# A two-layer MoE transformer kernel: the expert map's chain cut in two, its end and the routing of the first dense chunk moved

## The chip, the cores and the metric

The kernel runs on one core of one Trainium2 chip. The metric is the device time of one execution in microseconds (us); lower is better. A core has five engines that each work through their own list of instructions: TensorE (PE, matmuls and transposes), VectorE (DVE), ScalarE (ACT), GpSimd (POOL) and SyncE (SP, which here only issues DMAs). They wait for each other through semaphores.

## The reference, cut to what matters

Eight sequences of 256 tokens, width 128, go through two layers. Each is a "macaron": half of a feed-forward MoE, an attention, and half of the same MoE again.

```python
def moe(x):                      # x: 2048 x 128, 8 experts, 2 of them per token
    gate = x @ gate_w            # layer 1: x @ Wg.T
    w, sel = top_k(gate, 2); w = softmax(w)
    h = act(W1[e] @ x)           # swiglu in layer 0, relu in layer 1, for every expert e
    y = W2[e] @ h
    return sum over the two chosen experts of w * y

x = x + 0.5 * moe0(layernorm(x))
x = x + topk_attention(layernorm(x))     # a0: 8 heads, keeps the largest 25 of 256 scores a row
x = x + 0.5 * moe0(layernorm(x))
x = x + 0.5 * moe1(x)
x = x + cross_attention(x, source, value)  # a1: 16 heads of 64, elu, normalised q and k, layernorm
x = x + 0.5 * moe1(x)
```

(The attention of layer 1 ends with a layernorm of its own.) A token's result depends on its two experts only, so an expert needs to be run on the tokens that chose it alone.

## The kernel before

**Tiling.** The 2048 tokens are four chunks of 512, each four tiles of 128. In each of the four MoE stages one chunk is "dense" (groups D0 to D3: every expert is run on all its tokens, and the result is weighted with 0 or the gate's weight) and three chunks are "sorted" (groups S0 to S3). The program order on PE is D0, S0, a0, S1, D1, D2, S2, a1, S3, D3. All engines follow orders written out by hand: a dense group is a loop over steps j, one for half an expert, a sorted group a loop over blocks n, and functions named `pe_beside_d0(e, j)`, `dve_beside_s1(e, n)` and so on place the work of neighbouring stages between them. So while D0 runs, the routing of the three parts (chunks) p1, p2, p3 of S0 is done beside it.

**Routing of a part.** ACT normalises the part (`act_xn`, L1011), after POOL has raised the variance to -1/2 (L2284, L2286). PE transposes it (`pe_T`, L339), ACT copies it out (`act_xnT`, L1004), PE makes the gate's logits (`pe_logits`, L348), DVE takes the two largest (`dve_top2`), ACT the gate's weight by `act_th`, DVE writes the one-hot matrix O (`dve_choice`, L1539), PE ranks the tokens within each expert by matmuls of O (`pe_rank_part`, L356 to L360), DVE turns the ranks into rows of a table (`dve_place_part`, posu, L1590), and POOL scatters the part's normalised rows to these rows of the DRAM table xsc, eight indirect DMAs a part (L2304).

**The map.** A sorted group has 20 blocks: 12 of 256 rows and 8 of 128. How many blocks an expert gets is known only when all three parts are counted. `place_end_steps` (L1598 to L1713) is a generator of 34 small steps of DVE (one or a few instructions each), each waiting for the one before it. It makes emap (the expert of each block, L1665), then rmap (the first row of each block, L1680), then delta (L1681 to L1689) and, for each token, the row posg where its expert's output will stand (L1696 to L1713). `some(steps, n)` issues n of these steps. In D0 four a step from j = 8 on and six from j = 14; in D2 the same from j = 9; in a0 at units 60, 61 and 62; in a1 between the accumulates of the last pairs.

**Start of a sorted group.** SP (`sync_blocks`, L2468) waits for emap, loads it into registers, waits for rmap and loads that, and issues four loads of experts' weights (ws, L2452: 450 KB each in layer 0, 321 KB in layer 1), and then, after all scatters have landed, four loads of x rows (xb, L2463). In S3 the x and the weight loads alternate, x first. PE transposes a block's rows (L422), ACT copies them out (L1053), then come the first layer (L434) and the second (L447); DVE multiplies and writes the output (L1758, L1761, L1767). Experts' outputs go to DRAM, and POOL gathers them by posg (L2320) much later, when the group is done.

**The dense expert.** First layer L391, ACT's two activations (L1036, L1038), DVE's clip and product (L1725, L1728, written to hb), second layer L403, DVE's weighted add into x (L1740).

**a0.** 64 units a of one sequence and one head each, on 256 queries in two tiles. DVE searches each row's largest scores with MAX8 and MATCH_REPLACE8 (L1910, L1912; `TK`, ten instructions a unit), and issues one step of `a0_steps` ahead of each. Then POOL makes the mask and applies it (`any_select`, L1940 and L1946), except for the last unit, where DVE does it. PE needs the masked scores for the product with the values. `dve_a0_nrm` (L1919, L1922) divides by the row sum. Counts of the parts of S1 finish at unit 58.

## Time and profile before

| | us |
|---|---|
| median of three runs | 1023.37 |
| their range | 1020.9 to 1025.99 |
| the profiled execution | 1017.63 |
| its span, first to last instruction | 1015.7 |
| PE busy | 921.1 (91%) |
| DVE busy | 784.4 (77%) |
| ACT busy | 566.3 (56%) |
| POOL busy | 461.4 (45%) |

The profiled execution is 5.7 us shorter than the median. In the rows below, a line begins with the start and the length in us; L with a number is the line of the kernel above; a bracket at the end says how long the engine had been idle and which instruction or DMA ended the idle time. "x4" is a row that groups four instructions of one form. The mean granted clock of TensorE over the span was 0.82 of full speed.

### The profile page before, as it was taken

How to read it: one execution, taken by the hardware profiler on the slowest of the kernel's cores; microseconds unless marked ns; L12 is line 12 of the kernel's file. 1: busy time of each engine (PE TensorE's matmuls, PEld its weight loads, DVE VectorE, ACT ScalarE, POOL GpSimd, SP SyncE). 2: the span in 40 equal slices, each digit the busy share in tenths (PEclk: the TensorE clock that was granted, in tenths of full speed). 3: DMA queues.
4: the chain of work that ended last, by engine and by line, in shares of the span. 5: the costliest groups of instructions: out<-in, count | busy, mean ns of one | idle time of the engine just before them, and what ended most of it. 6: DMA issues, size and time to landing. Idle time of an engine off the chain costs nothing.

```text
span 1015.7 us, 17822 instructions
## 1 busy us (share of the span) xinstructions
PE 921.1 (91%) x4996; PEld 703.2 (69%) x4996; DVE 784.4 (77%) x3201; ACT 566.3 (56%) x1329; POOL 461.4 (45%) x538
## 2 busy tenths in 40 slices
PE   4989978999999898985999999989999999999992
PEld 2658856777777776764896567865666767667972
DVE  5874899999999999999355887346788787777343
ACT  3527754455555545532575463777666767663640
POOL 1630169898667857866001765003612041043044
PEclk9989965555555555555799999999999999999997
DMA  9965603000330000002577323640100000005852
GB/s 313 311 209 175 188 27 143 14 14 14 74 33 8 14 1 4 14 5 92 175 225 229 101 69 118 202 142 26 41 4 1 2 22 1 2 22 173 251 164 69
DMA packets 65184, 93.67 MB, mean 92 GB/s; under 512 B 12336, under 2 KB 43200, under 8 KB 64960
## 3 DMA queue, kind: packets, MB, share of 16 engines
q1 hardware_dynamic: 47424, 71.55, 23.1%
q0 software_dynamic: 6144, 12.60, 4.2%
q10 hardware_dynamic: 11520, 8.39, 2.6%
q8 instruction: 42, 0.69, 0.3%
q14 instruction: 54, 0.44, 0.1%
HBM read 69.94 MB, written 28.86 MB: 97 GB/s over the span
## 4 chain that ended last, share of the span: by engine, by line
PE 45%; DVE 26%; POOL 3%; issue 3%; ACT 2%; DMA 2%; SPq 1%; POOLq 0%; ACTq 0%; DVEq 0%
PE bank L831 11%; DVE vb L1910 10%; DVE sg L1912 9%; PE bank L816 5%; PE bank L434 5%; PE bank L391 3%; PE bank L447 3%; PE bank L806 3%; PE bank L800 3%; PE bank L403 2%; POOL yg L2320 2%; PE bank L581 2%; DMA xb<-xsc 2%; PE bank L422 1%; PE bank L550 1%
## 5 line engine op out<-in xcount | busy, mean ns | idle before, releaser
L2320 POOL DMA_INDIRECT yg<-ys,posg x96 | 95.9, 999 | 127.1 <-issue 65.4
L1910 DVE MAX8 vb<-sg 128x8 f32<-128x256 f32 x384 | 143.2, 411 | 0.0
L1940 POOL TENSOR_SCALAR vb<-sS,vb 128x256 f32<-128x256 f32 x126 | 116.4, 935 | 56.0 <-DVE vb L1910 54.6
L2304 POOL DMA_INDIRECT xsc<-xnS,posu x96 | 97.1, 1012 | 42.3 <-issue 21.9
L581 PEld LDWEIGHTS bank<-kn,qn 128*128 128x128 f32 x512 | 110.3, 316 | 1.5 <-ACT qn L1196 1.5
L1190 ACT ACTIVATE hb<-sS,negm 128x256 f32<-128x256 f32 x128 | 57.9, 502 | 94.5 <-POOL negm L2336 93.1
L581 PE MATMUL bank<-kn,qn 128*128 128x17 f32 x512 | 104.9, 345 | 1.0 <-ACT qn L1196 1.0
L1912 DVE MATCH_REPLACE8 sg<-vb,sg 128x256 f32<-128x256 f32 x256 | 102.5, 406 | 0.0
L434 PE MATMUL bank<-xbT,ws 128*128 128x256 f32 (+1 forms) x480 | 100.7, 347 | 0.6 <-DVE hbM L1761 0.5
L1946 POOL TENSOR_TENSOR hb<-vb,hb 128x512 f32<-128x512 f32 x63 | 80.2, 1274 | 33.5 <-ACT hb L1190 24.6
L391 PE MATMUL bank<-xnT,ws 128*128 128x512 f32 x192 | 92.5, 610 | 0.8 <-ACT xnT L1004 0.8
L434 PEld LDWEIGHTS bank<-xbT,ws 128*128 128x128 f32 x480 | 77.7, 197 | 7.9 <-issue 1.8
L2068 DVE SCALAR_TENSOR_TENSOR zacc<-bank,rden,zacc 128x128 f32<-128x128 f32 x256 | 79.8, 346 | 3.9
L567 PE MATMUL bank<-pk,hb 128*128 128x128 f32 x256 | 67.2, 415 | 16.5 <-POOL hb L1946 16.5
L403 PEld LDWEIGHTS bank<-ws,hb 128*128 128x128 f32 x512 | 63.2, 196 | 19.9 <-issue 18.8
L550 PE MATMUL bank<-zacc,exb 16*128 16x256 f32 x244 | 70.6, 673 | 5.2 <-ACT sS L1178 5.2
L567 PEld LDWEIGHTS bank<-pk,hb 128*128 128x128 f32 x256 | 48.3, 217 | 38.1 <-POOL hb L1946 25.9
L831 PEld LDWEIGHTS bank<-VO,sS 128*128 128x128 f32 x512 | 60.9, 191 | 19.2 <-ACT hb L1302 9.6
L831 PEld LDWEIGHTS bank<-VO,hb 128*128 128x128 f32 x512 | 60.6, 191 | 19.0 <-issue 10.9
L447 PE MATMUL bank<-ws,hbM 128*128 128x128 f32 x512 | 70.2, 275 | 2.0 <-DVE ysb L1767 2.0
L447 PEld LDWEIGHTS bank<-ws,hbM 128*128 128x128 f32 x512 | 66.9, 192 | 6.7 <-DVE hbM L1761 2.7
L403 PE MATMUL bank<-ws,hb 128*128 128x128 f32 x512 | 64.0, 280 | 5.6 <-DVE x L1740 5.6
(245 smaller groups left out, 1921.6 us busy)
## 6 DMA issues: line engine op xcount, KB each, us to landing
ws<-tab_m SPq DMA_DIRECT2D x48, 450.0 KB, 4.4
ws<-tab_m SPq DMA_DIRECT2D x56, 321.0 KB, 3.9
xsc<-qn SPq DMA_DIRECT2D x3, 2048.0 KB, 15.5
xb<-xsc SPq DMA_DIRECT2D x48, 128.0 KB, 4.2
ys<-ysb ACTq DMA_DIRECT2D x48, 128.0 KB, 3.4
pk<-packed SPq DMA_DIRECT2D x1, 3209.0 KB, 10.8
...
```

Of the source, the lines that this page charges most:

```text
L391: i = e.matmul(u.hid(j, s)[:, :], w[:, f:f + P], xnT[:, chunk(u.c)], start=True, stop=True)
L403: i = e.matmul(bank[2 + x_ % 2][:, t * P:t * P + P], hbD[:, (2 * x_ + a) % 4 * CN + t * P:(2 * x_ + a) % 4 * CN + t * P + P], ws[(u.w0 + x ...
L434: i = e.matmul(g.hid(b, s, a)[:, 0:width(n)], w[:, f:f + P], xbT[b % 2][:, 0:width(n)], start=True, stop=True)
L447: i = e.matmul(bank[2 + b % 2][:, t * P:t * P + P], hbM[:, half(b)][:, a * width(n) + t * P:a * width(n) + t * P + P], ws[(g.w0 + n) % SLO ...
L567: i = e.transpose(bank[6 + a % 2][:, n * P:n * P + P], pS[:, q:q + P], cst("ident"))
L581: i = e.matmul(bank[2 + g][:, h * W:h * W + W], pT[:, q:q + P], V0[p][:, (t * H0 + h) * W:(t * H0 + h + 1) * W], start=t == 0, stop=t == 1)
L831: i = e.matmul(bank[n % 2][:, j * W1:j * W1 + W1], AT[g % 2][:, a:a + P], VO[:, (2 * h + t) * W1:(2 * h + t + 1) * W1], start=t == 0, stop ...
L1910: e.max(m8s[:, m:m + 8], s).then_inc(A["tk"], 1)
L1912: e.match_replace(wk[:, n * S:n * S + S], m8s[:, m:m + 8], s, -3.0e38).then_inc(A["tk"], 1)
L1940: i = e.tensor_scalar(msk[:, n * S:n * S + S], sS[:, s:s + S], m[:, n, TOPK - 1:TOPK], None, ALU.is_ge)
L2304: e.indirect_dma_start(xsc[:, :], at(posu[g.p], t, k), xnS[:, g.tile(t)], None).then_inc(s_sc, 16)
L2320: e.indirect_dma_start(yg[:, y:y + D], None, ys[:, :], at(posg[g.p], g.order[t], k)).then_inc(s_g[t % GY], 16)
```

## The change

`place_end_steps` becomes two generators. `map_steps` ends with rmap; `posg_steps` waits for rmap (M.map at 2i + 2) and makes delta and posg. Their arithmetic is the same.

In D0 the routing of p2 and p3 stands half an expert (one j) later on PE, ACT and DVE, except that ACT's `act_xn(p3)` moves from j = 3 to j = 2. On PE the transposes of p2 now stand behind the rank of p1. The map of S0 is issued five steps a j from j = 9 on, where it was four from j = 8.

posg is made beside the group's own blocks: four steps a block from n = 0 in S0, two from n = 0 in S1, three from n = 11 in S2, two from n = 3 in S3. The map of S1 is issued five steps in unit 62 and five in unit 63 of a0, and the rest after the last unit's mask, ahead of `dve_a0_nrm`. The map of S2 is issued five steps a j from j = 9 of D2. The map of S3 stays beside the last pairs of a1. POOL's and SP's orders don't change. Apart from the diff below, `map_steps` and `posg_steps` hold the code of the old function. Line numbers after are one lower up to about L1680 and seven to fifteen higher behind (L1910 becomes L1918).

```diff
@@ pe_beside_d0
-            elif j == 2:
-                e.wait_ge(R["lg"], p1.q + 1)
-                pe_T(e, p2)
             elif j == 3:
                 pe_rank_part(e, p1)
+                pe_T(e, p2)
+            elif j == 4:
                 pe_logits(e, p2)
-            elif j == 4:
+            elif j == 5:
                 e.wait_ge(R["lg"], p2.q + 1)
                 pe_T(e, p3)
-            elif j == 5:
+            elif j == 6:
                 e.wait_ge(M["off"], p1.nth)
                 pe_rank_part(e, p2)
                 pe_logits(e, p3)
-            elif j == 7:
+            elif j == 8:
                 e.wait_ge(M["off"], p2.nth)
                 pe_rank_part(e, p3)
@@ act_beside_d0
             elif j == 2:
                 act_th(e, p1)
+                act_xn(e, p3)
+            elif j == 3:
                 act_xnT(e, p2)
-            elif j == 3:
-                act_xn(e, p3)
-            elif j == 4:
+            elif j == 5:
                 act_th(e, p2)
                 act_xnT(e, p3)
-            elif j == 6:
+            elif j == 7:
                 act_th(e, p3)
@@ the two generators
-        def place_end_steps(e, g):
+        def map_steps(e, g):
...
             e.tensor_scalar(rmap[g.p][:, :], bsum[:, :], float(P), None, ALU.mult).then_inc(M["map"], 1)
+
+        def posg_steps(e, g):
...
+            e.wait_ge(M["map"], 2 * g.i + 2)
             e.scalar_tensor_tensor(out=delta[:, 0:E], in0=base[:, 0:E], scalar=-float(BS), in1=first, op0=ALU.mult,
                                    op1=ALU.add).then_inc(place, 1)
@@ dve_beside_d0
             elif j == 3:
                 dve_place_part(e, p1)
-                dve_top2(e, p2)
             elif j == 4:
                 dve_comb(e, D0)
+                dve_top2(e, p2)
+            elif j == 5:
                 dve_choice(e, p2)
-            elif j == 5:
+            elif j == 6:
                 dve_place_part(e, p2)
                 dve_top2(e, p3)
-            elif j == 6:
+            elif j == 7:
                 dve_choice(e, p3)
-            elif j == 7:
+            elif j == 8:
                 dve_place_part(e, p3)
...
-            if j >= 8:
-                some(ends0, 4 if j < 14 else 6)
+            if j >= 9:
+                some(map0, 5)
@@ dve_beside_s0
+            some(posg0, 4)
@@ a0_steps
-            elif a - 2 in RANK_A0 and RANK_A0[a - 2] == 2:
-                yield from itertools.islice(ends1, 12)
-            elif a - 3 in RANK_A0 and RANK_A0[a - 3] == 2:
-                yield from itertools.islice(ends1, 13)
-            elif a - 4 in RANK_A0 and RANK_A0[a - 4] == 2:
-                yield from ends1
+            elif a >= 8 * B - 2:
+                yield from itertools.islice(map1, 5)
@@ dve_a0
             any_select(e, 8 * B - 1)
+            for _ in map1:
+                pass
             dve_a0_nrm(e, B - 1, 1)
@@ dve_beside_s1
+            some(posg1, 2)
@@ dve_beside_d2
             if j >= 9:
-                some(ends2, 4 if j < 14 else 6)
+                some(map2, 5)
@@ dve_beside_s2
+            if n >= 11:
+                some(posg2, 3)
@@ dve_beside_s3
+            if n >= 3:
+                some(posg3, 2)
@@ the order of the groups on DVE
-            some(ends2, PLACES)
```

**The orders.** PE in D0, from the first layer of the second expert on, before. `bank4` to `bank7` hold first layers, `bank2` and `bank3` second layers, `ws0` to `ws7` the experts' weights:

```order
L391 MATMUL bank4<-xnT,ws1 128x512
L391 MATMUL bank5<-xnT,ws1 128x512
L339 MATMUL bank1<-pk0,xnS 128x128 x4
L391 MATMUL bank6<-xnT,ws1 128x512
L391 MATMUL bank7<-xnT,ws1 128x512
L403 MATMUL bank2<-ws0,hb 128x128 x8
L356 MATMUL bank0<-O,upto 128x32
L358 MATMUL bank0<-O,ones16 128x24
L358 MATMUL bank0<-O,ones16 128x16
L358 MATMUL bank0<-O,ones16 128x8
L360 MATMUL bank0<-O,ones16 128x8 x4
L348 MATMUL bank1<-pk0,xnT 128x8 x4
```

and after:

```order
L391 MATMUL bank4<-xnT,ws1 128x512
L391 MATMUL bank5<-xnT,ws1 128x512
L391 MATMUL bank6<-xnT,ws1 128x512
L391 MATMUL bank7<-xnT,ws1 128x512
L403 MATMUL bank2<-ws0,hb 128x128 x8
L356 MATMUL bank0<-O,upto 128x32
L358 MATMUL bank0<-O,ones16 128x24
L358 MATMUL bank0<-O,ones16 128x16
L358 MATMUL bank0<-O,ones16 128x8
L360 MATMUL bank0<-O,ones16 128x8 x4
L339 MATMUL bank1<-pk0,xnS 128x128 x4
L391 MATMUL bank4<-xnT,ws2 128x512
```

The transposes of part 2 (L339) stood in the middle of an expert's first layer, two rows above the second half, and stand behind the rank of part 1 (L356 to L360) now.

ACT in D0 at the same place, before. L1011 is a part's xn, four tiles; L1036 and L1038 are a first layer's two activations; L1017 is `act_th`:

```order
L1036 ACTIVATE sgM<-bank4,b1p 128x512
L1038 ACTIVATE vbM<-bank5,b1p 128x512
L1017 ACTIVATE th<-dif 128x4
L1004 ACTIVATE xnT<-bank1 128x512
L1036 ACTIVATE sgM<-bank6,b1p 128x512
L1038 ACTIVATE vbM<-bank7,b1p 128x512
L1011 ACTIVATE xnS<-x,rstdM3 128x128 x4
L1036 ACTIVATE sgM<-bank4,b1p 128x512
L1038 ACTIVATE vbM<-bank5,b1p 128x512
```

and after:

```order
L1035 ACTIVATE sgM<-bank4,b1p 128x512
L1037 ACTIVATE vbM<-bank5,b1p 128x512
L1016 ACTIVATE th<-dif 128x4
L1010 ACTIVATE xnS<-x,rstdM3 128x128 x4
L1035 ACTIVATE sgM<-bank6,b1p 128x512
L1037 ACTIVATE vbM<-bank7,b1p 128x512
L1003 ACTIVATE xnT<-bank1 128x512
L1035 ACTIVATE sgM<-bank4,b1p 128x512
L1037 ACTIVATE vbM<-bank5,b1p 128x512
```

The xn of part 3 (with `rstdM3`) stood behind the pair of `bank6` and stands ahead of it now.

DVE at the end of a0, before. L1910 and L1912 are the last unit's search, L1940 and L1946 its mask, L1919 and L1922 the division, L1758 the first block of S1:

```order
L1912 MATCH_REPLACE sg<-vb,sg 128x256 x2
L1910 MAX vb<-sg 128x8 x2
L1940 TENSOR_SCALAR vb<-sS,vb 128x256 x2
L1946 TENSOR_TENSOR hb<-vb,hb 128x512
L1919 RECIPROCAL rden<-bank3 128x8
L1922 TENSOR_TENSOR s2b<-bank3,rden 128x128
L1758 TENSOR_SCALAR vbM<-vbM 128x512
L1761 SCALAR_TENSOR_TENSOR hbM<-sgM,vbM 128x512
```

and after, where rmap of S1 is written by L1679 and the division has become L1927 and L1930:

```order
L1659 TENSOR_TENSOR posk<-beyond,neg2 128x96
L1660 TENSOR_TENSOR posk<-beyond,step 128x64
L1664 TENSOR_SCALAR emap1<-em 128x20
L1667 TENSOR_REDUCE bsum<-posk 128x20
L1670 SCALAR_TENSOR_TENSOR bsum<-jrow,bsum 128x12
L1671 SCALAR_TENSOR_TENSOR bsum<-jrow,neg2,bsum 128x8
L1675 SCALAR_TENSOR_TENSOR bsum<-em,bsum 128x20
L1679 TENSOR_SCALAR rmap1<-bsum 128x20
L1927 RECIPROCAL rden<-bank3 128x8
L1930 TENSOR_TENSOR s2b<-bank3,rden 128x128
```

Before, the division followed the mask, and rmap (L1680) stood some 40 rows above, in unit 62. After, eighteen instructions of the map stand between the mask (L1954, eleven rows above the first row shown) and the division.

## Rows read from the trace of the kernel before

**Rows 1.** The page, part 1: busy time, share of the span, instructions of TensorE.

```profile
PE 921.1 (91%) x4996; PEld 703.2 (69%) x4996; DVE 784.4 (77%) x3201; ACT 566.3 (56%) x1329; POOL 461.4 (45%) x538
```

**Rows 2.** Chain of waits in a0: start, us, engine, group, line.

```profile
329.74 1.30 DVE vb L1910 x4
...
334.72 1.30 DVE vb L1910 x4
```

**Rows 3.** Timeline of PE in D0: start, us, line, operation, tiles, [idle before <-releaser].

```profile
24.15 0.63 PE L339 MATMUL bank<-pk,xnS 128*128 128x128 f32 x4 [2.73 <-issue]
```

**Rows 4.** Timeline of DVE in D0.

```profile
26.91 0.19 DVE L1539 TENSOR_TENSOR O<-eq 128x32 bf16<-128x32 f32 x1
...
62.16 0.19 DVE L1680 TENSOR_SCALAR rmap<-bsum 128x20 int32<-128x20 f32 x1
```

**Rows 5.** Timeline of ACT in D0.

```profile
26.53 0.69 ACT L1036 ACTIVATE sgM<-bank,b1p 128x512 f32<-128x512 f32 x1 [0.76 <-PE bank L391]
...
27.69 1.64 ACT L1011 ACTIVATE xnS<-x,rstdM 128x128 f32<-128x128 f32 x4
```

**Rows 6.** Timeline of POOL in D0.

```profile
26.60 0.23 POOL L2286 TENSOR_TENSOR rstdM<-mvM,rstdM 128x4 f32<-128x4 f32 x1
...
61.41 0.96 POOL L2304 DMA_INDIRECT xsc<-xnS,posu  x1 [0.30 <-issue]
```

**Rows 7.** Timeline of SP's DMA queue at D0's end.

```profile
66.12 2.64 SPq L2463 DMA_DIRECT2D xb<-xsc  x4
```

**Rows 8.** Timeline of PE at D0's end and S0's start.

```profile
68.50 3.75 PE L403 MATMUL bank<-ws,hb 128*128 128x128 f32 x16 [3.93 <-DVE x L1740]
72.56 0.69 PE L422 MATMUL bank<-pk,xb 128*128 128x128 f32 x2 [0.30 <-DMA xb<-xsc]
```

**Rows 9.** Timeline of DVE at a0's end.

```profile
453.01 0.14 DVE L1605 TENSOR_TENSOR nb<-offs 128x8 f32<-128x8 f32 x1
...
455.30 1.14 DVE L1620 TENSOR_TENSOR low<-lower,pairs 128x64 f32<-128x64 f32 x1
...
475.63 0.18 DVE L1919 RECIPROCAL rden<-bank 128x8 f32<-128x8 f32 x1
...
482.06 0.69 DVE L1946 TENSOR_TENSOR hb<-vb,hb 128x512 f32<-128x512 f32 x1
```

**Rows 10.** Timeline of POOL at a0's end.

```profile
455.09 1.27 POOL L1946 TENSOR_TENSOR hb<-vb,hb 128x512 f32<-128x512 f32 x1
...
481.99 0.96 POOL L2304 DMA_INDIRECT xsc<-xnS,posu  x1 [0.30 <-issue]
```

**Rows 11.** Timeline of SP's DMA queue at a0's end.

```profile
484.36 1.89 SPq L2463 DMA_DIRECT2D xb<-xsc  x4
```

**Rows 12.** Timeline of PE at a0's end and S1's start.

```profile
488.48 0.64 PE L422 MATMUL bank<-pk,xb 128*128 128x128 f32 x2
...
490.14 3.62 PE L434 MATMUL bank<-xbT,ws 128*128 128x256 f32 x8
...
493.86 1.89 PE L434 MATMUL bank<-xbT,ws 128*128 128x256 f32 x8
```

**Rows 13.** Timeline of DVE at D2's end.

```profile
621.64 0.21 DVE L1642 TENSOR_REDUCE sbase<-low 128x8 f32<-128x64 f32 x1
...
622.79 1.12 DVE L1740 SCALAR_TENSOR_TENSOR x<-bank,comb,x 128x128 f32<-128x128 f32 x4
...
625.15 0.18 DVE L1680 TENSOR_SCALAR rmap<-bsum 128x20 int32<-128x20 f32 x1
...
625.96 0.43 DVE L1696 TENSOR_TENSOR posk<-eq,delta 128x96 f32<-128x96 f32 x2
```

**Rows 14.** Timeline of PE at S2's start.

```profile
634.82 0.41 PE L422 MATMUL bank<-pk,xb 128*128 128x128 f32 x2 [1.19 <-DMA xb<-xsc]
```

**Rows 15.** Timeline of PE at a1's end and S3's start.

```profile
928.34 1.13 PE L831 MATMUL bank<-VO,sS 128*128 128x129 f32 x8 [0.37 <-DVE zacc L2068]
929.76 1.13 PE L831 MATMUL bank<-VO,sS 128*128 128x129 f32 x8 [0.29 <-DVE zacc L2068]
```

More of the change, by code:

```diff
@@ L1680, in place_end_steps @@
             e.tensor_scalar(rmap[g.p][:, :], bsum[:, :], float(P), None, ALU.mult).then_inc(M["map"], 1)
+        def posg_steps(e, g):
+            done = g.place0 + 3 * PLACE_PART
+            place = M["place"]
+            first = offs[:, 0:E]
+            b8, s8 = bigs[:, 0:E], sbase[:, 0:E]
+            e.wait_ge(M["map"], 2 * g.i + 2)
             e.scalar_tensor_tensor(out=delta[:, 0:E], in0=base[:, 0:E], scalar=-float(BS), in1=first, op0=ALU.mult,
@@ L1946, in any_select, with dve_beside_s0 @@
             e.tensor_tensor(pS[:, q], msk[:, :], eS[:, q], ALU.mult).then_inc(A["p"], 1)
-        def dve_beside_s0(e, n):
+        def dve_beside_s0(e, n, posg0):
             if n == 0:
@@ L1997, in dve_a0 @@
         def dve_a0(e):
-            ends1 = place_end_steps(e, S1)
+            map1 = map_steps(e, S1)
             for a in range(8 * B):
-                beside = a0_steps(e, a, ends1)
+                beside = a0_steps(e, a, map1)
                 if a >= LEAD:
@@ L2165, in dve_a1_step, with dve_beside_s1 @@
                 dve_stats(e, S3.parts[2])
-        def dve_beside_s1(e, n):
+        def dve_beside_s1(e, n, posg1):
+            some(posg1, 2)
             if n == 2:
@@ L2220, in dve_beside_d2, with dve_beside_s2 @@
             if j >= 9:
[L2221 to L2223 removed]
+                some(map2, 5)
+        def dve_beside_s2(e, n, posg2):
+            if n >= 11:
+                some(posg2, 3)
             if 1 <= n < FB + 3:
@@ L2231, in dve_beside_s2, with dve_beside_s3 @@
                 dve_a1_step(e, n - NBLK)
-        def dve_beside_s3(e, n):
+        def dve_beside_s3(e, n, posg3):
+            if n >= 3:
+                some(posg3, 2)
             if n == 0:
@@ L2260, in vector_program @@
             dve_stats(e, S0.parts[0])
-            ends0 = place_end_steps(e, S0)
-            dve_dense(e, D0, lambda e, j: dve_beside_d0(e, j, ends0))
-            dve_blocks(e, S0, dve_beside_s0)
+            map0 = map_steps(e, S0)
+            dve_dense(e, D0, lambda e, j: dve_beside_d0(e, j, map0))
+            posg0 = posg_steps(e, S0)
+            dve_blocks(e, S0, lambda e, n: dve_beside_s0(e, n, posg0))
             dve_a0(e)
-            dve_blocks(e, S1, dve_beside_s1)
+            posg1 = posg_steps(e, S1)
+            dve_blocks(e, S1, lambda e, n: dve_beside_s1(e, n, posg1))
             dve_dense(e, D1, dve_beside_d1)
-            ends2 = place_end_steps(e, S2)
-            dve_dense(e, D2, lambda e, j: dve_beside_d2(e, j, ends2))
-            some(ends2, PLACES)
-            dve_blocks(e, S2, dve_beside_s2)
-            ends = place_end_steps(e, S3)
+            map2 = map_steps(e, S2)
+            dve_dense(e, D2, lambda e, j: dve_beside_d2(e, j, map2))
+            posg2 = posg_steps(e, S2)
+            dve_blocks(e, S2, lambda e, n: dve_beside_s2(e, n, posg2))
+            ends = map_steps(e, S3)
             for p in range(-1, PAIRS):
@@ L2275, in vector_program @@
                 pass
-            dve_blocks(e, S3, dve_beside_s3)
+            posg3 = posg_steps(e, S3)
+            dve_blocks(e, S3, lambda e, n: dve_beside_s3(e, n, posg3))
             dve_dense(e, D3, dve_beside_d3)
```

7 lines of the change are left out of this document (3 added, 4 removed).

## Prediction

> **What bounds the kernel now.** I read first the page's busy shares: TensorE (PE) is busy 921.1 of 1015.7 us [rows 1], so most stages end when PE ends. Then the chain of waits. Inside the first attention (a0) it holds nothing but DVE instructions; the pieces at 329.74 and 334.72 are the same place of two neighbouring units, and 4.98 us apart [rows 2]. So DVE sets a0, 64 units of 4.98 us, and PE sets the rest, except at the joints. A joint is where a sorted group starts: its first transpose T(0) needs the first x rows, and these need the map (emap, rmap), SP's register loads, four weight loads and four x loads. The change touches nothing but what stands around five joints, so I read the timelines of PE, ACT, POOL, DVE and SP around each, and asked which wait ends last there. Nothing but the joints can move much: the number of instructions is the same, and in the blocks DVE is not full.
>
> **D0's routing, half an expert later.** Before, PE stands 2.73 us ahead of the transposes of part 2 [rows 3], since ACT's xn of part 2 is late. After, these transposes come one step on, behind the rank of part 1, so this gap goes. But the rank of part 1 needs O of part 1, which DVE writes at 26.91 plus 0.19, that is 27.1 [rows 4]; PE, without its gap, is there at about 24.7 and waits 2.4 us. The order rows of ACT show the other cost: xn of part 3 now stands ahead of a pair of the dense layer's activations. It needs POOL's rstd, ready at 26.60 + 0.23 = 26.83 [rows 6], takes 1.64 us and so ends at about 28.5, and the pair that began at 26.53 [rows 5] begins 1.9 us later. From this pair come hb, DVE's next steps, and posu of part 1, with which POOL's scatters begin. Down the line I find three more short waits of PE, each because a rank or logits now stands one step behind a thing that was finished for free before: estimates of 0.7, 0.55 and 0.8 us. The sum is 2.4 + 0.7 + 0.55 + 0.8 - 2.73 = +1.7; placing each instruction by hand on the timeline gives +1.25 for the second layer at the 46th us. I take **+1.45 us**, between them.
> That reaches the end of D0 through the map: DVE makes it in the same steps 9 to 13, so rmap goes from 62.16 [rows 4] to about 63.6. From rmap's end (62.35) to T(0) (72.56) are 10.2 us [rows 4, 8]: SP's registers, weights, then x at 66.12 [rows 7], landing 6.4 us later. T(0) waits on that DMA by 0.30, and so follows rmap one for one. Dense work has slack there: PE waited 3.93 us ahead of the last second layer [rows 8], half of which was the posg steps that now move into S0. So moving posg out of D0 buys nothing at T(0): what it shortens was not last. The scatters end at 61.41 + 0.96 = 62.37 [rows 6], 3.8 us before the first x load; 1.9 later still does no harm. Bounds: 0 (the waits overlap with the gap) to +2.5 (they add up, and the pair's 1.9 as well).
>
> **posg0 in S0's, posg1 in S1's, posg3 in S3's blocks.** Twelve small steps each, the largest a pair of products that takes 0.43 us at 625.96 [rows 13]. They lie in the DVE's pauses beside blocks that PE sets; without this cover they would cost 3 to 4 us a group (my estimate from their twelve lengths). The gathers that read posg come far later. Taken at 0.
>
> **a0's end.** Units 60 to 62 go from 453.01 to 475.63, 22.6 us [rows 9], where three units alone take 3 x 4.98 = 14.9: 7.7 us are the map's and posg's 34 small steps. After, ten of the map's 22 steps stay, in units 62 and 63 (about 1.4 us), and twelve stand behind the last unit's mask. The mask ends at 482.06 + 0.69 = 482.75 before [rows 9]; after, at 482.75 - 7.7 + 1.4 = 476.5. The twelve steps are 18 instructions. S2's rows give them without a search between: from 621.64 to 625.15 + 0.18 are 3.7 us, less 1.03 for the add at 622.79 [rows 13], and 0.4 for three more: 3.1 us. So rmap is ready at 479.6, not at 466.4.
> Before, rmap was early. The four x loads went at 484.36, behind the last scatter (481.99 + 0.96) [rows 10, 11], with the weights long there, and T(0) came at 488.48, when PE had done the last attention products, not waiting [rows 12]. The order rows show what is new: rmap stands right before the recip of the last unit. After, the attention tail is done at about 482, and the chain from the map is last. It takes the 10.2 us of S0 (same weight size, weights ahead of x in one queue): 479.6 + 10.2 = 489.8, against 488.48 is **+1.3 us**. With S2's 9.5 us (625.33 to 634.82 [rows 13, 14]) and rmap 0.5 earlier it is +0.1; with a DVE stall as below, up to +3.0. The 6.3 us that DVE saves are eaten by the wait for weights and x.
> Two of the small steps met POOL's mask work before: the product at 455.30 took 1.14 us, while POOL's of 1.27 us ran from 455.09 [rows 9, 10]; two larger products take 0.43 together at 625.96 [rows 13], about 0.2 each. The Trainium skill, Advanced Engine Details and Errata, Mode Summary, says that VectorE's second SBUF port is shared with GpSimd, so that the two block each other. By that rule a product of the ten that stay could stall by 0.9 us again, and those behind the mask could not, as POOL has only scatters then.
>
> **D2, five steps for four.** rmap, at 625.15, moves up by some 0.6 us, and SP, which had emap earlier, is quicker by up to 0.4. PE waited 1.19 us for x at T(0) [rows 14], which is all that there is to win: **-1.0** (-1.2 to -0.4).
>
> **posg2 in S2's last nine blocks.** These are short blocks of PE, and DVE has the keys of the next attention beside them. Three steps of up to 0.8 us ahead of an expert's output: 0 to +1.0, by that length; I take **+0.4**.
>
> **S3.** Before, posg's steps between the last accumulates held PE 0.37 and 0.29 us at 928.34 and 929.76, and T(0) followed [rows 15]. Without them this is gone, and T(0) moves up by 1 to 1.6 us, until the first weights are the last: **-0.9** (-1.6 to -0.3).
>
> **Sum.** 1.45 + 1.3 - 1.0 + 0.4 - 0.9 = +1.25 us. On the profiled execution's own 1017.63 us (span 1015.7 and what lies around it) this is 1018.9; that execution lies 5.7 below the median of 1023.37, so the median goes to **1024.6**. A measurement tells no less than about 0.5%, 5.1 us, from no change.
>
> **Rivals.**
> A, faster: a0's whole cut arrives. If x lands soon after the attention tail, at 482.2 where I say 489.8, S1 starts 6.3 us earlier: 1.25 - 1.3 - 6.3 = -6.3, time 1017.0. For it: before, x landed 4.1 us after its issue (484.36 to 488.48 [rows 11, 12]). Against: there the weights had been issued 16 us before; here they stand right in front, as in S0. Chance 0.12.
> B, D0's gap is really won: PE's 2.73 goes and no new wait comes, since the timing by hand of O and xn is too dark. rmap moves with PE: -2.7 for +1.45, sum -2.9, time 1020.5. Against it is the row of O at 26.91. Chance 0.14.
> C, slower: PE's clock. T(0) at S0 and S1 finds PE at the lower of its two levels: the first eight matmuls of a block's first layer take 3.62 us at 490.14 and 1.89 at 493.86 [rows 12]. After, PE idles 7 us ahead of S1's T(0), not at all before; if the clock comes back one block later at S0 and at S1, that is 1.7 each, and with two DVE stalls of 0.9 at the map: 1.25 + 3.4 + 1.8 = +6.5, time 1029.8. It decides from the point where the return falls after the second block's first layer. Against: at 488 the clock was already low, so there is little left to lose. Chance 0.12.
> The Trainium skill, TensorE: Matmul & The Clock Gate, What's actually happening, has the clock follow how busy PE was of late, in windows that run on by themselves; by that rule the return need not move with T(0), and steps.
> D, the parts cancel or hide: 0 to -2, all in the noise, time 1022.4. Chance 0.10. My forecast, 1023.5 to 1027, has 0.52.
>
> **Numbers.** Faster by over 0.5% is A, 0.12; slower is C, 0.12; the rest 0.76. The range 1018 to 1030 leaves out A's larger half and what lies above C, under 0.2; the bounds of the five terms add to -2.7 and +5.8, 1020.7 to 1029.2, and lie inside.
>
> **What would show it.** D0: PE's gap at 24.15 gone and one of about 2.4 ahead of the first rank; rmap at 63.6, T(0) at 74.0. a0: last mask ends near 476.5, rmap near 479.6, T(0) of S1 waiting for a DMA of x near 489.8. S2: T(0) waits 0.2 or nothing. S3: no idle before the last products. Wrong if rmap in D0 is earlier than 62, if S1's T(0) comes before 487, or if the clock is low for a second block of S0 or S1.

## The result, and the profile after

| | before | after |
|---|---|---|
| median, 20 runs each | 1021.37 us | 1026.49 us |
| range | 1016.01 to 1026.96 | 1020.98 to 1033.38 |
| profiled execution | 1017.63 (span 1015.7) | 1027.72 (span 1025.7) |
| ratio, 95% interval | | 1.0051 (1.0032 to 1.0070) |

The changed kernel is slower by 0.51%, 5.1 us between the medians. It lies in the range 1018 to 1030 and 1.9 us above the forecast of 1024.6. The forecast of +1.25 us was under the 0.5% that I took a measurement to tell; with 20 runs the loss can be told, and it is just at that line. The two spans differ by 10 us, since the profiled execution of before was a short one of its kind (17 of its 20 runs were longer) and that of after one on the long side (13 of 20 were shorter). So nothing below rests on one pair of traces: each stretch is compared over the traces of all fourteen kernels.

The page of after differs from [rows 1] in little but the idle time: PE is busy 3.5 us more in 10 us more span.

```profile
PE 924.6 (90%) x4996; PEld 706.0 (69%) x4996; DVE 785.5 (77%) x3201; ACT 566.4 (55%) x1329; POOL 458.9 (45%) x538
```

**D0.** PE's timeline of after; it answers to [rows 3]. The 2.73 us gap at the transposes (L339) is gone, and four waits are new: for O of part 1 (L1538), for part 2's copy, and twice ahead of a rank (L356).

```profile
28.39 0.19 PE L356 MATMUL bank<-O,upto 128*128 128x32 bf16 x1 [1.55 <-DVE O L1538]
...
31.43 1.06 PE L348 MATMUL bank<-pk,xnT 128*128 128x8 f32 x8 [0.47 <-ACT xnT L1003]
...
38.64 0.18 PE L356 MATMUL bank<-O,upto 128*128 128x32 bf16 x1 [0.39 <-issue]
...
46.19 0.18 PE L356 MATMUL bank<-O,upto 128*128 128x32 bf16 x1 [0.99 <-issue]
```

ACT's timeline of after, for [rows 5]: xn of part 3 waits 3.05 us for POOL, and the pair of activations (L1035, L1037) stands behind it.

```profile
28.10 1.65 ACT L1010 ACTIVATE xnS<-x,rstdM 128x128 f32<-128x128 f32 x4 [3.05 <-POOL rstdM L2301]
29.65 0.67 ACT L1035 ACTIVATE sgM<-bank,b1p 128x512 f32<-128x512 f32 x1
```

DVE, SP and PE at the end of D0, for [rows 4, 7, 8]: rmap, the four weight and the four x loads, the last second layer, and T(0) of S0.

```profile
65.49 0.19 DVE L1679 TENSOR_SCALAR rmap<-bsum 128x20 int32<-128x20 f32 x1
```

```profile
67.33 1.93 SPq L2467 DMA_DIRECT2D ws<-tab_m  x4
69.45 2.25 SPq L2478 DMA_DIRECT2D xb<-xsc  x4
```

```profile
69.40 2.02 PE L403 MATMUL bank<-ws,hb 128*128 128x128 f32 x16 [1.86 <-DVE x L1747]
76.92 0.69 PE L422 MATMUL bank<-pk,xb 128*128 128x128 f32 x2 [5.49 <-DMA xb<-xsc]
```

The dense group is done earlier than before (its last wait fell from 3.93 to 1.86 us), and PE then stands 5.49 us for x, where it stood 0.30 before.

**a0's end.** DVE's first search of unit 60 (459.92), its mask and rmap, SP's loads, PE's T(0) in after; they answer to [rows 9, 11, 12].

```profile
459.92 0.73 DVE L1918 MAX8 vb<-sS 128x8 f32<-128x256 f32 x2
...
482.79 0.69 DVE L1954 TENSOR_TENSOR hb<-vb,hb 128x512 f32<-128x512 f32 x1
...
486.29 0.17 DVE L1679 TENSOR_SCALAR rmap<-bsum 128x20 int32<-128x20 f32 x1
```

```profile
488.36 1.92 SPq L2467 DMA_DIRECT2D ws<-tab_m  x4
490.52 2.62 SPq L2478 DMA_DIRECT2D xb<-xsc  x4
```

```profile
488.76 0.66 PE L592 MATMUL bank<-pk,s2b 128*128 128x128 f32 x2 [0.67 <-issue]
497.41 0.66 PE L422 MATMUL bank<-pk,xb 128*128 128x128 f32 x2 [8.00 <-DMA xb<-xsc]
```

The attention's tail is over at 489.4, and PE idles 8.00 us. From rmap to T(0) are 11.1 us; 10.2 had been taken.

**S2's late blocks.** DVE, POOL and PE of after. DVE's products of posg2 (L1703; they come in three pairs, of which two are shown) beside POOL's two products for the keep of a1, and the outputs (L1774) that PE waits for:

```profile
676.45 0.41 DVE L1703 TENSOR_TENSOR posk<-eq,delta 128x96 f32<-128x96 f32 x2
...
679.23 2.21 DVE L1703 TENSOR_TENSOR posk<-eq,delta 128x96 f32<-128x96 f32 x2
```

```profile
678.81 1.27 POOL L2389 TENSOR_TENSOR zacc<-xn,pk 128x512 f32<-128x512 f32 x1 [25.69 <-DVE xn L2037]
680.04 1.28 POOL L2391 TENSOR_TENSOR x<-x,pk 128x512 f32<-128x512 f32 x1
```

```profile
679.08 0.68 PE L447 MATMUL bank<-ws,hbM 128*128 128x128 f32 x4 [0.63 <-DVE ysb L1774]
...
682.17 0.68 PE L447 MATMUL bank<-ws,hbM 128*128 128x128 f32 x4 [1.42 <-DVE ysb L1774]
```

A pair of products that takes 0.41 us at 676.45 takes 2.21 us at 679.23, where POOL's run from 678.81 to 681.3. POOL's own two are 1.27 and 1.28 us long.

**S3.** T(0) comes 4.55 us behind rmap where it came 5.75 behind it, but PE then waits for x of the third block, which it did not before:

```profile
942.04 0.44 PE L422 MATMUL bank<-pk,xb 128*128 128x128 f32 x2 [0.75 <-DMA xb<-xsc]
```

**The stretches of all kernels.** Microseconds from the traces. "T(0)" is the first L422 of the group (as after's 76.92 and 497.41 above). "a0" runs from the first division (L1919) to the end of the last mask, "from unit 60" from the first search of unit 60 to the same end. "S2" runs from its T(0) to the first product with the values of a1, "D1, D2" from D1's first second layer (L403) to T(0) of S2, "S3" from its T(0) to D3's first second layer.

| kernel | rmap, S0 | T(0), S0 | a0 | from unit 60 | mask to T(0), S1 | rmap to T(0), S1 | D1, D2 | S2 | rmap to T(0), S3 | S3 |
|---|---|---|---|---|---|---|---|---|---|---|
| before | 62.16 | 72.56 | 314.3 | 29.7 | 5.7 | 22.2 | 83.9 | 58.8 | 5.75 | 41.65 |
| after | 65.49 | 76.92 | 310.9 | 23.6 | 13.9 | 11.1 | 83.3 | 61.1 | 4.55 | 42.80 |
| D0's edit alone (e1) | 64.25 | 75.58 | 315.3 | 29.8 | 5.7 | 22.4 | 85.3 | 58.7 | 5.87 | 41.64 |
| posg alone (e2) | 62.93 | 73.65 | 315.9 | 27.5 | 6.3 | 20.6 | 84.4 | 62.2 | 4.56 | 42.79 |
| S1's map and posg (e3) | 62.43 | 72.69 | 311.8 | 23.6 | 13.9 | 11.1 | 85.3 | 58.8 | 5.88 | 41.64 |
| after, map1 early (e7) | 65.42 | 75.65 | 313.2 | 27.5 | 6.3 | 20.6 | 82.5 | 61.6 | 4.56 | 42.10 |
| after, D0 undone (e5) | 62.49 | 72.47 | 311.9 | 23.5 | 13.8 | 11.0 | 84.1 | 61.6 | 4.56 | 42.70 |
| after, xn3 behind (e6) | 64.81 | 74.89 | 311.9 | 23.6 | 13.9 | 11.0 | 81.6 | 61.1 | 4.56 | 42.25 |
| after, posg2 early (e9) | 66.16 | 76.01 | 309.1 | 23.6 | 13.7 | 10.9 | 82.5 | 59.2 | 4.56 | 42.67 |
| after, loads in turn (e10) | 65.91 | 76.12 | 309.1 | 23.5 | 7.2 | 4.4 | 84.1 | 61.1 | 4.56 | 42.96 |
| combined (e8) | 62.30 | 73.90 | 313.1 | 27.5 | 6.3 | 20.6 | 83.3 | 59.0 | 4.56 | 42.30 |
| combined, late map, S1 in turn (e11) | 62.24 | 72.65 | 310.8 | 23.5 | 7.3 | 4.5 | 84.2 | 58.5 | 4.56 | 43.10 |
| the same, all in turn (e12) | 63.03 | 69.12 | 308.8 | 23.6 | 7.3 | 4.5 | 81.6 | 58.2 | 4.55 | 42.81 |
| before, all in turn (e13) | 62.76 | 72.64 | 316.3 | 29.7 | 5.7 | 22.2 | 84.1 | 58.2 | 5.75 | 41.65 |

The columns S2 and S3 repeat within about 1 us among kernels that are alike there. The a0 column scatters by up to 3 us and the column D1, D2 by up to 2.6. All of a0's scatter lies ahead of unit 60, where no kernel differs: from unit 60 on, the fourteen kernels fall into three groups that repeat within 0.1 us.

### The profile page after: what moved, and what is told of

Same layout as the page of the kernel before. It is cut to its first block, busy times and chain, and to the rows that moved or that the text cites. A ratio compares the mean times of both kernels' runs of the same rounds, so it can differ in the third digit from the quotient of the medians.

```text
span 1025.7 us, 17822 instructions
## 1 busy us (share of the span) xinstructions
PE 924.6 (90%) x4996; PEld 706.0 (69%) x4996; DVE 785.5 (77%) x3201; ACT 566.4 (55%) x1329; POOL 458.9 (45%) x538
## 4 chain that ended last, share of the span: by engine, by line
PE 50%; DVE 21%; POOL 3%; issue 3%; ACT 2%; DMA 2%; SPq 1%; POOLq 0%; ACTq 0%; DVEq 0%
PE bank L830 10%; DVE vb L1918 8%; DVE sg L1920 7%; PE bank L815 5%; PE bank L434 5%; PE bank L447 4%; PE bank L391 4%; PE bank L403 3%; PE bank L805 3%; PE bank L799 3%; PE bank L580 3%; POOL yg L2335 2%; PE bank L549 2%; PE bank L566 2%; PE bank L422 1%
## 5 line engine op out<-in xcount | busy, mean ns | idle before, releaser
L2335 POOL DMA_INDIRECT yg<-ys,posg x96 | 95.7, 997 | 127.8 <-issue 62.3
L1918 DVE MAX8 vb<-sg 128x8 f32<-128x256 f32 x384 | 142.9, 411 | 0.0
L1954 POOL TENSOR_TENSOR hb<-vb,hb 128x512 f32<-128x512 f32 x63 | 80.2, 1272 | 37.1 <-ACT hb L1189 27.7
L566 PE MATMUL bank<-pk,hb 128*128 128x128 f32 x256 | 67.9, 418 | 10.3 <-POOL hb L1954 10.2
L403 PEld LDWEIGHTS bank<-ws,hb 128*128 128x128 f32 x512 | 63.1, 196 | 18.2 <-issue 16.8
L403 PE MATMUL bank<-ws,hb 128*128 128x128 f32 x512 | 64.0, 280 | 3.9 <-DVE x L1747 3.9
## 6 DMA issues: line engine op xcount, KB each, us to landing
tab_m<-packed SPq DMA_DIRECT2D x5, 512.0 KB, 11.1
```

Source lines behind the costliest of these rows:

```text
L403: i = e.matmul(bank[2 + x_ % 2][:, t * P:t * P + P], hbD[:, (2 * x_ + a) % 4 * CN + t * P:(2 * x_ + a) % 4 * CN + t * P + P], ws[(u.w0 + x ...
L566: i = e.transpose(bank[6 + a % 2][:, n * P:n * P + P], pS[:, q:q + P], cst("ident"))
L1918: e.max(m8s[:, m:m + 8], s).then_inc(A["tk"], 1)
L2335: e.indirect_dma_start(yg[:, y:y + D], None, ys[:, :], at(posg[g.p], g.order[t], k)).then_inc(s_g[t % GY], 16)
```

## The experiments

All ratios are to the kernel before, on the same chip. A difference in us behind a ratio is the ratio's; medians of so few runs differ from it by up to 3 us (e1's ratio says +2.7, its median 0.9 above before's). A difference between two ratios is uncertain by about 0.3%, 3 us. Where D0, the maps or posg are "undone", their code is that of the kernel before.

**e1: D0's edit alone.** The kernel before with this:

```diff
@@ PE, ACT and DVE beside D0: as in the change
-            if j >= 8:
-                some(ends0, 4 if j < 14 else 6)
+            if j >= 9:
+                some(ends0, 5)
```

> The kernel before with D0's edit alone: routing of parts 2 and 3 half an expert later, map0 five steps a j from j = 9; posg0 follows in D0 as before, the rest as before. Theory 1 (the routing is the main loss, through rmap): first scatter 3 us later, rmap near 65.5 instead of 62.2, T(0) of S0 near 76.5 instead of 72.6, and the time 3 to 5 us above before. Rival (D0's delay is absorbed later, or is a mere shift of one execution; the loss is made at the map behind the mask): T(0) of S0 may be late, but the time is within 1.5 us of before.

Measured 1.0026 (1.0004 to 1.0048), 2.7 us. The first scatter came at 32.61 (before 30.74), rmap at 64.25, T(0) at 75.58. PE's waits in D0 are those of after:

```profile
27.17 0.19 PE L356 MATMUL bank<-O,upto 128*128 128x32 bf16 x1 [2.19 <-DVE O L1538]
...
30.20 1.06 PE L348 MATMUL bank<-pk,xnT 128*128 128x8 f32 x8 [0.47 <-ACT xnT L1003]
```

So D0's edit is a loss by itself, and T(0) carries it. It is a little under the 3 to 5 us expected, as rmap is (64.25 for 65.5), and over the rival's 1.5.

**e2: only the four posg chains moved.**

```diff
-            some(ends2, PLACES)
@@ beside S0, S1, S2 and S3
+            some(posg0, 4)
+            some(posg1, 2)
+            if n >= 11:
+                some(posg2, 3)
+            if n >= 3:
+                some(posg3, 2)
```

> The kernel before with only the four posg chains moved beside their groups' own blocks; all maps and the routing as before. Theory 1: free in S0, S1 and S3; D2's end and a1's end gain up to 1 us each, a0's unit 61 and 62 lose their posg steps so that the last mask ends 3 us earlier (near 479.5), T(0) of S1 3 us earlier; S2's last blocks cost 2 us. Sum -3 us. Rival (the steps in the blocks cost as much as they saved): within 1 us of before, with PE waiting for outputs (y) in S1 and S3 blocks too.

Measured 1.0000 (0.9975 to 1.0026). No gain: from unit 60 to the last mask DVE takes 27.5 us instead of 29.7, but S2 is 3.4 us longer, S3's start is 1.2 us shorter and S3 itself 1.1 us longer. The rival's number came out, by the mechanism of theory 1 in S2 and by one that neither had in S3: one wait for an output, of 0.18 us, stands in S3, and 0.7 of the 1.1 us is there by the fourth block. PE begins S3 earlier against rmap, and the x loads, which hang on rmap, do not.

**e3: only S1's map and posg moved.**

```diff
@@ a0_steps, dve_a0, dve_beside_s1: as in the change; all else as before
+            elif a >= 8 * B - 2:
+                yield from itertools.islice(map1, 5)
...
+            for _ in map1:
+                pass
             dve_a0_nrm(e, B - 1, 1)
```

> The kernel before with only S1's map and posg moved: ten steps in units 62 and 63, the rest behind the last mask, posg1 in S1's blocks. Theory 1 (T(0) of S1 follows rmap by 10 to 11 us): last mask near 476.5, rmap near 479.6, T(0) near 490.2, 1.5 to 2.5 us later than before, PE idle 7 to 8 us ahead of it; time +1 to +3. Rival (DVE's six us arrive, the loss of the changed kernel is D0's alone): T(0) near 483 to 486 and the time 3 to 6 us below before.

Measured 1.0016 (0.9993 to 1.0039). PE's timeline, the attention's last product and T(0) of S1:

```profile
485.89 0.66 PE L593 MATMUL bank<-pk,s2b 128*128 128x128 f32 x2 [0.67 <-issue]
494.49 0.66 PE L422 MATMUL bank<-pk,xb 128*128 128x128 f32 x2 [7.93 <-DMA xb<-xsc]
```

The wait is the 8 us of after, with D0 as before; T(0) follows rmap by 11.1 us. The mask came at 480.61, not at 476.5, though from unit 60 on it was as early as forecast (23.6 us for 29.7): the rest of this a0, ahead of unit 60, was 3.6 us longer than before's. Theory 1 stands for the chain; the rival's T(0) at 483 to 486 did not come. The time alone, with no change inside its interval, would not show it.

**e7: after, S1's map early.**

```diff
-            elif a >= 8 * B - 2:
-                yield from itertools.islice(map1, 5)
+            elif a - 2 in RANK_A0 and RANK_A0[a - 2] == 2:
+                yield from itertools.islice(map1, 12)
+            elif a - 3 in RANK_A0 and RANK_A0[a - 3] == 2:
+                yield from itertools.islice(map1, 13)
+            elif a - 4 in RANK_A0 and RANK_A0[a - 4] == 2:
+                yield from map1
```

> The changed kernel with S1's map put back to units 60 to 62 of a0 (posg1 stays in S1's blocks). Theory 1: the mask ends 3 us later than in the changed kernel relative to a0's start, rmap is early, weights are in place ahead of the mask, and T(0) of S1 waits for nothing but the attention's tail: 3 to 5 us earlier than in the changed kernel; time about before +0 to +1, 4 us under the changed one. Rival (the place of the map decides nothing): same as the changed kernel, before +5.

Measured 1.0012 (0.9986 to 1.0039), so 0.4% under the changed kernel's 1.0051. T(0) of S1 came 6.3 us behind the mask, without waiting, at 491.21, 6.2 us earlier than in after (1.3 of it from S0's start). The place of the map behind the mask costs about 4 us: by the times, and by the traces, where unit 60 to T(0) takes 27.5 + 6.3 us here and 23.6 + 13.9 in after.

**e5: after, D0 undone.** The edit is the D0 part of the change, backwards.

> The changed kernel with D0's routing and map0's pace of the kernel before; all else changed. Theory 1 (D0's edit costs 2 to 3 us at T(0) of S0): rmap near 62.5, T(0) of S0 near 73, PE's 2.73 us gap at T(p2) back and no wait ahead of the ranks; time 2 to 3 us below the changed kernel, before +2 to +3. Rival (D0's edit is neutral, its delay belonged to the first loads of that execution): same as the changed kernel.

Measured 1.0032 (1.0010 to 1.0054): 0.2%, 2 us, under the changed kernel, which the times alone can't tell from nothing. The traces can. PE at D0's end:

```profile
66.59 3.08 PE L403 MATMUL bank<-ws,hb 128*128 128x128 f32 x16 [1.89 <-DVE x L1748]
72.47 0.69 PE L422 MATMUL bank<-pk,xb 128*128 128x128 f32 x2 [2.81 <-DMA xb<-xsc]
```

T(0) is back at 72.47. And even with rmap as before, PE now waits 2.81 us for x: posg moved out of D0 makes the dense end earlier, and the loads don't follow.

**e9: after, posg2 early.**

```diff
-            if n >= 11:
-                some(posg2, 3)
+            if n >= 2:
+                some(posg2, 2)
```

> The changed kernel with posg2 two steps a block from n = 2 of S2 instead of three a block from n = 11. Theory 1 (the products of posg2 fell beside POOL's two products of 1.27 us for the keep of a1, and one pair took 2.21 us instead of 0.42, holding an output that PE waits for): no product of posg over 0.6 us, from T(0) of S2 to the first product with the values (VO) 58.8 us as before instead of 61.1; time 2 to 3 us below the changed kernel. Rival (the twelve steps cost what they are long, wherever they stand in S2): the stretch stays at 60 us or more, with waits for outputs in the early blocks.

Measured 1.0015 (0.9998 to 1.0031): 0.36%, 3.7 us, under the changed kernel. S2 takes 59.2 us. DVE's timeline, two of the pairs of products:

```profile
651.37 0.43 DVE L1703 TENSOR_TENSOR posk<-eq,delta 128x96 f32<-128x96 f32 x2
...
654.44 0.43 DVE L1703 TENSOR_TENSOR posk<-eq,delta 128x96 f32<-128x96 f32 x2
```

The same instructions, away from POOL's products, take 0.43 us, and the loss in S2 is gone. The rival, that twelve steps cost their length wherever they stand, falls.

**e10: after, S1's x and weight loads in turn.**

```diff
@@ sync_blocks, at its three places
-            if g is S3:
+            if g is S3 or g is S1:
```

> The changed kernel with SP's loads of S1 in the order of S3: x and weights in turn, x first, where four weight loads stood ahead of four x loads. Theory 1 (T(0) of S1 waits for x behind 1.8 MB of weights): from rmap to T(0) 4 to 6 us instead of 11.1, and the first layer of the first block begins 3 to 4 us earlier than now; later blocks may wait for weights; time 1 to 3 us below the changed kernel. Rival (the wait is the landing of the scatters or SP's register loads, not the weights): rmap to T(0) stays at 9 us or more.

Measured 1.0009 (0.9995 to 1.0024): 0.42%, 4.3 us, under the changed kernel. SP's and PE's timelines:

```profile
486.33 0.36 SPq L2478 DMA_DIRECT2D xb<-xsc  x1
486.88 0.35 SPq L2467 DMA_DIRECT2D ws<-tab_m  x1
```

```profile
486.64 0.66 PE L592 MATMUL bank<-pk,s2b 128*128 128x128 f32 x2 [0.67 <-issue]
488.59 0.66 PE L422 MATMUL bank<-pk,xb 128*128 128x128 f32 x2 [1.29 <-DMA xb<-xsc]
490.85 0.69 PE L422 MATMUL bank<-pk,xb 128*128 128x128 f32 x2 [1.60 <-DMA xb<-xsc]
```

From rmap to T(0) are 4.4 us, and PE's wait falls from 8.00 to 1.29 us. That shows what nearly all of the waiting was: 1.8 MB of weights ahead of the first x in the queue, not the registers nor the scatters. Some is given back: the second transposes now wait 1.60 us for x, and S1 itself is 1.8 us longer than in after.

**e6: after, xn of part 3 behind.**

```diff
                 act_th(e, p1)
-                act_xn(e, p3)
             elif j == 3:
                 act_xnT(e, p2)
+                act_xn(e, p3)
```

> The changed kernel with ACT's xn of part 3 behind the copy of part 2's transposes, not ahead of the pair of activations. One look, at the rows of D0. Theory 1 (this move on ACT is more than half of D0's loss): no 3.05 us idle of ACT ahead of xn of part 3 with the pair behind it; posu of part 1 and the first scatter 1.5 to 2.5 us earlier, rmap 1 us earlier than in the changed kernel. Rival (the loss is in PE's waits for O): rmap and PE's waits ahead of the ranks as in the changed kernel.

One execution, profiled (1024.77 us), so its time says nothing. ACT's xn of part 3:

```profile
28.24 1.64 ACT L1010 ACTIVATE xnS<-x,rstdM 128x128 f32<-128x128 f32 x4
```

The idle time of ACT is gone and the first scatter came 4.1 us earlier than in after and 2.9 earlier than in e1 (29.75), yet rmap came at 64.81, within the 64.25 to 66.16 of the other five kernels with D0's edit and 0.6 behind e1's. PE's waits were 2.38, 0.97 and 0.30 us, 3.65 in sum, where e1 had 4.04. So the scatters were held by ACT's order, and rmap was not: theory 1 falls here for rmap, the rival's reading (PE's waits for O and for the ranks) holds.

**e8: the parts that pay.** The changed kernel with D0 undone (as e5), the map of S1 early (as e7) and posg2 early (as e9).

> The parts that pay: routing of D0 and all maps but S2's as in the kernel before, S2's map five steps a j, posg of S0, S1 and S3 in their blocks as in the changed kernel, posg2 two steps a block from n = 2 of S2. Theory 1: T(0) of S0 as before, the last mask of a0 2.4 us earlier, T(0) of S2 0.6 and T(0) of S3 1.2 earlier, no loss in S2: time 3 to 5 us below before. Rival (posg in the blocks gives back there what it saves in a0): within 1 us of before.

Measured 0.9952 (0.9927 to 0.9977), 1016.19 us against 1020.93: 4.9 us faster than before.

**e11: e8 with S1's map late again, and S1's loads in turn.** The edits are those of the change and of e10.

> The combined kernel (e8) with S1's map as in the changed kernel, ten steps in units 62 and 63 and the rest behind the mask, and S1's x and weight loads in turn. Theory 1: the last mask 3.5 us earlier than in e8, rmap 2.8 us behind it, T(0) 4.4 us behind rmap, so T(0) of S1 about 2 us earlier than in e8; time 1 to 3 us below e8, 5 to 8 below before. Rival (the weights, now the last, hold the first blocks by as much): T(0) may be earlier, the first dense matmul after S1 is not; time as e8.

Measured 0.9947 (0.9927 to 0.9966), no more than e8 by the times. T(0) of S1 is 3.6 us earlier than in e8, but T(0) of S0 was 1.3 earlier too and S1 itself took 2.1 us more (62.4 for 60.3), so most of it was given back. It was not given back to the weights, as the rival has it: PE waits for none in S1. It waits 1.84 us for x at the second transposes (488.62, DMA xb), and the first block's first layer takes 3.62 us where e8's takes 2.96.

**e12: e11 with the loads in turn in every sorted group.**

```diff
-            if g is S3 or g is S1:
+            if True:
```

> e11 with x and weights in turn in S0 and S2 as well. Theory 1: T(0) of S0 and S2 wait for PE, not for x; S0's has 0.3 us to win and S2's about 1, so 1 us below e11 at most. Rival (x ahead of the weights makes the second block's weights late): PE waits for weights or x in the first blocks, and the time is e11 +1 or more.

Measured 0.9882 (0.9866 to 0.9898) in four runs, 1007.81 us against 1019.82: 12 us faster than before, and 6.2 under e11's median, where 1 us was expected. PE at D0's end:

```profile
67.26 2.02 PE L403 MATMUL bank<-ws,hb 128*128 128x128 f32 x16 [1.89 <-DVE x L1748]
69.12 0.38 PE L422 MATMUL bank<-pk,xb 128*128 128x128 f32 x2
```

T(0) of S0 comes 6.1 us behind rmap, right behind the dense end, with no wait, 3.5 us earlier than in e11. From T(0) to a0's first division are 93.8 us, 1.6 less than in e11, and the clock goes with that. Windows of 5 us; behind the five engines' busy times stand the granted clock, the DMA share and GB/s. Before, from 69 on:

```profile
69.00:74.00 5.00, 4.13 (x19) 3.47 (x18) 2.15 (x8) 0.38 (x1) 0.00 (x0) 0.50 0.99 359
74.00:79.00 5.00, 5.00 (x18) 4.16 (x18) 0.43 (x1) 2.52 (x7) 0.00 (x0) 0.67 0.92 349
```

After, from 74 on:

```profile
74.00:79.00 5.00, 1.52 (x5) 1.11 (x6) 0.00 (x0) 0.52 (x2) 0.00 (x0) 0.55 1.05 390
79.00:84.00 5.00, 5.00 (x20) 3.93 (x18) 1.12 (x2) 3.17 (x9) 0.00 (x0) 0.77 0.59 222
```

and e12, from 69 on:

```profile
69.00:74.00 5.00, 4.43 (x26) 3.71 (x25) 1.98 (x6) 3.36 (x9) 0.00 (x0) 1.00 0.99 377
74.00:79.00 5.00, 4.96 (x29) 4.36 (x28) 3.93 (x25) 3.86 (x11) 1.49 (x4) 1.00 1.03 394
```

In this execution the clock stays at its upper level (1.00), and the first blocks run at 1.9 us a first layer from the start. In before it was as low at the first block as in after, so the change itself lost nothing more by the clock at S0. That the missing wait is what kept it up in e12 isn't shown, since it can fall ahead of that wait. e11 has the same 1.89 us of waiting ahead of its last second layer and runs that layer at the slow pace, where e12's took 2.02 us:

```profile
66.34 3.58 PE L403 MATMUL bank<-ws,hb 128*128 128x128 f32 x16 [1.89 <-DVE x L1748]
```

The other 1 us of the 6.2, and the stretches of D1 and D2, which are 2.6 us shorter in e12's trace than in e11's, I can't place.

**e13: before, the loads in turn in every sorted group, nothing else.**

> The kernel before with one edit: SP's x and weight loads in turn, x first, in S0, S1 and S2 as in S3; routing, maps and posg untouched. Theory 1 (what bound S0's and S2's start was x behind four weight loads): T(0) of S0 2.5 to 4 us earlier, the granted clock at full from there, T(0) of S2 about 1 us earlier, S1 unchanged (T(0) there came behind the attention's tail); posg in D0 still holds the last expert's add, so a little less than e12 gained over e11; time 3 to 6 us below before. Rival (e12's gain over e11 needs posg out of D0, or is partly a short a0 in its executions): within 2 us of before.

Measured 0.9959 (0.9940 to 0.9977), 3 to 4 us faster. But T(0) of S0 did not move (72.64), against what was expected:

```profile
69.09 3.75 PE L403 MATMUL bank<-ws,hb 128*128 128x128 f32 x16 [3.98 <-DVE x L1740]
72.64 0.63 PE L422 MATMUL bank<-pk,xb 128*128 128x128 f32 x2
```

T(0) stands right behind the dense end, which posg in D0 holds back (3.98 us waiting for DVE's add). So at S0's start before the change there were two chains of the same length: DVE's posg and last add on one side, rmap, weights and x on the other. Undoing one alone gives nothing (e5's T(0) at 72.47, e13's at 72.64); both together give 3.4 us (e12's at 69.12). What e13 did gain lies elsewhere: from T(0) of S0 to a0's first division it takes 94.8 us for 95.9, T(0) of S2 follows rmap by 8.3 us where it followed by 9.5 to 9.7 (its wait of 1 us for x is gone), and S2 is 0.6 us shorter, 3 us in sum.

## Why the prediction was right, and where not

**The range and the sign** held: a small loss, made at S0 and S1, with a gain in D2. The loss is larger than the sum: 5.1 us between the medians for 1.25, 3.9 more. That the median of 1026.49 still lies 1.9 from the forecast and inside its 1023.5 to 1027 is luck in part: the forecast starts from 1023.37, the median of three runs, and that of twenty is 2.0 lower. Two terms, D0 and S2, were mis-sized, one gain was given back, and the a0 term was about right. A loss of over 0.5% had 0.12 with me, under rival C, and C's mechanism, a later return of the clock, did not come. None of the three signs of being wrong came: rmap of S0 was not under 62, T(0) of S1 not under 487, the clock not low for a second block.

**D0, forecast +1.45 (0 to +2.5).** Mechanism right, size too small. PE's waits: 4.0 us new for 2.73 gone in e1, +1.3, as placed by hand. But rmap was late by 2.8 us (mean 65.3 of the six kernels with the edit, 62.5 of the eight with the old routing) and T(0) by 2.9 (75.9 against 72.9, without e12, whose loads bind no more). What failed is the step "DVE makes it in the same steps 9 to 13, so rmap goes from 62.16 to about 63.6", and with it the 2.73 us taken off as pure loss. That gap was slack as well. PE's second group of four first-layer matmuls takes 1.88 us in six of the traces (before, e1, e5, e6, e8, e11) and 2.92 to 3.60 us in the other eight, whatever the routing. PE in e1 and in after:

```profile
16.98 1.88 PE L391 MATMUL bank<-xnT,ws 128*128 128x512 f32 x4
```

```profile
17.79 2.93 PE L391 MATMUL bank<-xnT,ws 128*128 128x512 f32 x4
```

and in e12, with a slow start and the old routing:

```profile
24.69 0.66 PE L339 MATMUL bank<-pk,xnS 128*128 128x128 f32 x4 [0.66 <-DVE lg L1497]
```

With the old routing the gap ahead of the transposes shrinks from 2.73 to 0.66 us and takes most of the late start in: rmap goes from 62.3 on average to 62.8. With the new routing there is no such gap, and it goes from 64.5 (e1, e6) to 65.7 (after, e7, e9, e10). So the edit costs 2.2 us at rmap with a quick start and 3.0 with a slow one, and part of after's 3.3 was the start of its execution. This is read from the traces; no run sets the start apart, and why it is slow in some executions stays open (the granted clock reads 1.00 there in all). As to ACT's order, e6 shows that it moved the scatters and not rmap; the 1.9 us that I had inside the bound played no part. The claim that T(0) follows rmap by 10.2 us held (9.9 to 11.6), and so did "moving posg out of D0 buys nothing at T(0)", though e13 and e12 show its other half: it buys 3.4 us once the loads don't bind.

**a0, forecast +1.3 (+0.1 to +3.0).** All steps of the chain are in the traces: the mask earlier, rmap 2.8 us behind it (3.1 forecast), T(0) 11.1 us behind rmap (10.2 forecast). From unit 60 to the mask's end the eight late-map kernels take 23.6 us and those with map and posg in it (before, e1, e13) 29.7, so the mask came 6.1 us earlier, where 6.3 was forecast. The chain behind the mask is 8.2 us longer. The difference, +2.1, is inside the bound, and the mechanism and nearly the size were right. (The whole a0 column would say +3.4, with the scatter ahead of unit 60 in it.) Of the 6.1 us, 2.2 come by moving posg1 alone (e2, 27.5 us), and e7 against after says that the map's place behind the mask loses 4 us. (The rmap of before, at 466.25, stood in unit 61, not 62.) Rival A, the whole cut arrives, did not come, for the reason given against it: the weights stand in front, and e10 shows it. Its 4.1 us from x's issue to T(0) was not x's landing, as T(0) did not wait for x there; in e10 T(0), which does wait, comes 2.3 us behind the issue.

**The product that stalls.** I had looked for DVE's stall beside POOL in a0, where the product at 455.30 had [rows 9, 10]. It did not stall after (L1619, the same step, took 0.32 us at 476.13). The stall came in S2, where posg2 now met POOL's 1.27 us products: 2.21 us for 0.41. A second product of S1's map had been stretched before, beside another 1.27 us product of POOL (1.25 us at 462.55), so both stalls left a0 and are in the 6.1 us. The Trainium skill, Advanced Engine Details and Errata, Mode Summary, has VectorE's second port shared with GpSimd, so that GpSimd's instructions and VectorE's two-port ones block each other. This trace agrees as far as VectorE's products wait, 1.8 us beside 2.5 us of POOL's work; that they are two-port ones, as the section's rule asks, no run here shows. **S2, forecast +0.4 (0 to +1.0)**, measured +2.7 (61.1 to 62.2 us in the six kernels with posg2 late, 61.4 on average, and 58.2 to 59.2, 58.7 on average, in the others). The step that failed is the bound "by that length": a step was priced by its own length beside an idle POOL, when the paragraph on a0 had the price of a stall. POOL's timeline of before would have shown it: its two products stand at 671.05 and 672.28, 1.27 us each, among the last blocks of S2.

**D2, forecast -1.0**: about -1.4 (D1 and D2 take 84.6 us on average in before, e1, e2, e3 and e13, 83.2 in the kernels with the new pace other than e12), in a column that scatters by up to 2.6 us; firm is that PE's wait of 1.0 to 1.2 us for x at T(0) of S2 is gone in every kernel with the new pace. **S3, forecast -0.9**: rmap to T(0) fell by 1.2 us in every kernel with posg3 moved, and S3 itself grew in every one, from 41.65 to between 42.1 and 43.1, by 1.0 on average. The x and weight loads hang on rmap, which had not moved; PE being there earlier only moves the wait from DVE to the first three blocks (in after to the third block's x, 942.04). The step that failed is "until the first weights are the last": the loads behind the first block's were not asked for. Net -0.2.

**The clock**, rival C, did not return a block later; T(0) of S1 found it at the lower level as before. But the reverse was worth asking: at S0 the first block ran at the lower level in before already, and e12, in its one trace, ran it at the upper one.

**What stays open.** The single terms add to 2.9 + 2.1 + 2.7 - 1.4 - 0.2 = +6.1 and the medians say +5.1, with an interval of 3.3 to 7.1; the two agree. Not settled are why PE's start in D0 is slow in eight traces of fourteen, why a0 ahead of unit 60 takes between 284.6 and 288.4 us in kernels that are the same there, and why the clock fell at D0's end in e11 and not in e12.
